# Expert outputs accumulated by DMA into one DRAM row per token, with the combine moved into the experts' block

## The chip, the cores and the metric

The kernel runs on one core of one Trainium2 chip. The metric is the device time of one launch in microseconds (us). In the profile the engines are PE (TensorE matmuls, PEld its weight loads), DVE (VectorE), ACT (ScalarE), POOL (GpSimd) and SP (SyncE, which only issues DMAs and waits). Line numbers (L762) are lines of the kernel's file; those of the changed kernel lie 2 to 40 lines behind those of the kernel before.

## What is computed

One transformer layer with adaptive layer norm over 4 batches of 1024 tokens, 128 features wide: causal linear attention with 16 heads, then a mixture of 8 experts, top 2 per token, 1024 slots per expert.

```python
x = x + ga * attention(layernorm(x) * (1 + ca) + sa)
h = layernorm(x) * (1 + cb) + sb
scores = softmax(h @ wg); gvals, gidx = top_k(scores, 2); gvals /= sum(gvals)
pos = place in the expert's queue (first choices of all tokens, then second); kept if pos < 1024
y[e] = gelu(disp[e] @ w1[e] + b1[e]) @ w2[e] + b2[e]
out = x + gb * sum_k(gvals[k] * y[gidx[k], pos[k]])
```

The gates `ga` and `gb` (one 128-vector per batch) are kept away from zero: `g = (2*(g >= 0) - 1) * max(abs(g), 0.25)`. A token whose two places were both past the limit gets no expert output.

## The kernel before

The program is four blocks, one behind the other: setup, attention, experts, combine.
**Setup** (L157 on) loads and splits the weights and makes the gates' raw values, `ga_b` and `gb_b` [128, 4*128] (DVE, L333).

**Attention** walks 32 chunks of 128 tokens in a software pipeline. Step c works on chunk c+1 (projections q, k, the feature projections pq, pk, and v), chunk c (scores, attend, state) and chunk c-1 (output projection, second norm, routing). Steps -2 to 3 and the last six are written out, the rest is a loop of two. In step -1 POOL runs `bound_gates` (L805 to L813), ten operations on 128x512 that put `ga_b` and `gb_b` to their bounded values; `gate_step` counts to 10. In step 0 DVE goes from the state mask (L755) straight to the sum of squares of q (L664), `exponent` of q (L673) and on. PE's `pk` projection (L423) of a step waits until DVE has taken both `pq` banks. In each step c >= 1 POOL forms `x2_now` (L855, L858), the residual after attention, and copies it into `x_sb` (L864); it also scatters the routed rows into the DRAM buffer `dispatched` (L842, indirect DMA). SP blanks `dispatched` at the block's start, loads the first experts' weights and zeroes `y_rows` with eight 512 KB DMAs (L909). POOL ends the block by waiting until its scatters have landed.

**Experts**: 16 groups of 4 tiles of 128 slots, two groups to an expert. For group g SP loads the region (L961), DVE merges (L1060), PE transposes (L1002), multiplies by w1 (L1011 to L1013), ACT does Gelu (L1029), PE multiplies by w2 (`down`, L993) two groups later, DVE adds the bias and multiplies by the slot weight (L1074, L1078), and POOL scatters the 4 tiles by indirect DMA (L975), 128 rows of 512 bytes each, into `y_rows` [8192, 128]. A token's first choice goes to row `token`, its second to row `4096 + token`, so that no two writes meet. DVE may write the buffer `y_sb[par]` again when the scatters of two groups before have landed (`y_stored0/1`).

**Combine**: SP loads `y_rows` back in eight DMAs of 512 KB (L1114), two per batch; DVE adds the two (L1130) and multiplies by the gate (L1132); POOL (for the last batch DVE, L1136) adds the residual (L1143); SP stores four times 512 KB (L1121) and waits for them.

Of the kernel before, what the change touches and what calls it, by code (L numbers as in the profile page):

```python
# [21 lines left out]
F32 = mybir.dt.float32  # L22
# [8 lines left out]
P = 128  # L31

def build(nc, x, omega, wq, wk, wv, wo, bo, wg, w1, b1, w2, b2, cond, wmod, out):
# [24 lines left out]
    y_rows = nc.dram_tensor("y_rows", [2 * N, D], F32, kind="Internal").ap()  # L59

    with ExitStack() as ctx:
# [37 lines left out]
        gb_b = sb("gb_b", [P, (B + 1) * D])  # L99
        bo_b = sb("bo_b", [P, D])  # L100
# [57 lines left out]
        def setup():  # L158
            with ExitStack() as tmp:
# [13 lines left out]
                with nc.Block() as block:  # L173
# [171 lines left out]
        def attention():  # L345
            with ExitStack() as tmp:
# [64 lines left out]
                with nc.Block() as block:  # L411
# [240 lines left out]
                    def _(dve):  # L652
                        def step(c, par):
# [146 lines left out]
                    def _(pool):  # L800
# [15 lines left out]
                        def step(c, par):  # L816
# [80 lines left out]
                    def _(sp):  # L897
# [18 lines left out]
        def experts():  # L916
            with ExitStack() as tmp:
# [17 lines left out]
                BODY = 2 * GPE  # L935

# [17 lines left out]
                with nc.Block() as block:  # L954
                    @block.sync
                    def _(sp):
# [10 lines left out]
                        on_groups(sp, step)  # L967

                    @block.gpsimd
                    def _(pool):  # L970
                        def scatter(g, par):
                            pool.wait_ge(sem("y_out"), g + 1)
                            apart(pool)
# [5 lines left out]
                        pool.wait_ge(sem("y_zeroed"), 16 * (2 * N // (P * BLANK)))  # L979
                        on_groups(pool, lambda g, j, e: scatter(g, j % 2))  # L980
                        for par in range(2):
                            pool.wait_ge(sem(f"y_stored{par}"), NG // 2 * 16 * GS)

                    @block.tensor
                    def _(pe):
                        def down(g, par, w):
# [3 lines left out]
                            pe.wait_ge(sem("y_out"), times(g - 1))  # L990
                            for t in range(GS):
                                for k in range(KH):
                                    mm = pe.matmul(psum[6 + par][:, t * D:(t + 1) * D], hidden[par][:, k, t * P:(t + 1) * P],  # L993
                                                   w2_sb[w][:, k, :], start=(k == 0), stop=(k == KH - 1))
                            mm.then_inc(sem("y_in"), 1)

                        def step(g, j, e):
# [6 lines left out]
                            if at_least(g, 2):  # L1004
                                down(g - 2, par, 1 - w)
                            pe.wait_ge(sem("rowsT_split"), g + 1)
# [8 lines left out]
                        down(NG - 2, 0, 1)  # L1015
# [23 lines left out]
                    def _(dve):  # L1039
# [7 lines left out]
                        def merge(g, j, par):  # L1047
# [11 lines left out]
                            for t in range(GS):  # L1059
# [6 lines left out]
                            dve.scalar_tensor_tensor(out=slot_id[j][:], in0=second[:, bass.ds(g * GS, GS)], scalar=float(N),  # L1066
                                                     in1=rows[par][:, :, D], op0=ALU.mult, op1=ALU.add).then_inc(sem("ids_ready"), 1)
# [31 lines left out]
                        y_out(NG - 1, 3, 1, E - 1)  # L1099
        experts()  # L1100

        def combine():
            with ExitStack() as tmp:
# [66 lines left out]
```

## Time and profile before

| | |
|---|---|
| median of 3 runs | 835.1 us (834.77 to 837.45) |
| profiled execution, its own time | 837.07 us |
| its span, first to last instruction | 835.3 us |
| mean granted TensorE clock | 0.947 of full |
| attention block, about | 25 us to 667 us |
| experts block, about | 673 us to 803 us |
| combine block, about | 809 us to 835 us |

Times in the rows are counted from the span's start. A row of the timeline gives start, duration, engine, line, operation, and in brackets how long the engine had been idle and what released it.

### The profile page before, as it was taken

Reading aid. Unit: us, or ns where it says so; the run is one execution under the profiler, and the core shown is the slowest. Engines: PE = TensorE matmul, PEld = TensorE weight load, DVE = VectorE, ACT = ScalarE, POOL = GpSimd, SP = SyncE. Lnnn points to the kernel's source line nnn. Section 1 sums busy time; section 2 is a strip of 40 time slices with the busy share of each in tenths; the row PEclk is TensorE's granted clock in tenths of the full one; section 3 lists DMA queues with packets and bytes.
Section 4 is the critical chain, followed back from the end, with each engine's and each line's share of the span. In section 5 each row is a group of like instructions: output and inputs, shape, how many; then the busy total and the mean of one; then the engine's idle time right before and its main releaser. Section 6 shows DMA issues by size and latency. Waiting matters only on the chain. (4 is left out here: it accounts for less than half of the span.)

```text
span 835.3 us, 25225 instructions
## 1 busy us (share of the span) xinstructions
PE 745.8 (89%) x9447; PEld 647.6 (78%) x9447; DVE 560.6 (67%) x1717; ACT 377.8 (45%) x733; POOL 341.5 (41%) x618
## 2 busy tenths in 40 slices
PE   6799999999999999999999999999998139999900
PEld 6578888888888888888888888888887129999900
DVE  5567777777777777777777777777775136666307
ACT  3454545545455554454555554545442024444300
POOL 2251344444443333444444333344444503555634
PEclk9899999999999999999999999999998559999965
DMA  8790000000000000000000000000000045464126
GB/s 251 314 352 2 9 8 9 8 6 6 8 12 6 6 6 6 6 6 6 6 6 10 10 6 6 6 6 8 8 9 16 13 116 139 143 174 117 52 89 237
DMA packets 43396, 46.08 MB, mean 55 GB/s; under 512 B 3901, under 2 KB 35809, under 8 KB 43353
## 3 DMA queue, kind: packets, MB, share of 16 engines
q1 hardware_dynamic: 35504, 34.53, 12.9%
q0 software_dynamic: 4096, 8.42, 3.0%
q10 hardware_dynamic: 3752, 2.56, 1.0%
q8 instruction: 27, 0.44, 0.2%
q14 instruction: 17, 0.13, 0.0%
HBM read 22.21 MB, written 23.36 MB: 55 GB/s over the span
## 5 line engine op out<-in xcount | busy, mean ns | idle before, releaser
L145 POOL TENSOR_TENSOR rs<-var,power 128x1 f32<-128x1 f32 x64 | 36.3, 567 | 253.8 <-DVE var L140 253.7
L975 POOL DMA_INDIRECT y_rows<-y_sb,row_id x64 | 62.6, 978 | 73.6 <-DVE y_sb L1078 57.2
L659 DVE TENSOR_TENSOR scores<-bank,causal 128x512 f32<-128x512 f32 x128 | 81.8, 681 | 0.0
L842 POOL DMA_INDIRECT dispatched<-h_cur,slot x64 | 67.1, 1048 | 23.1 <-issue 22.2
L449 PE MATMUL bank<-phiT_q,phiT_k 64*128 64x128 f32 x1024 | 74.4, 285 | 0.0
L477 PE MATMUL bank<-v_sb,scores 128*64 128x65 f32 x2048 | 74.2, 226 | 0.0
L449 PEld LDWEIGHTS bank<-phiT_q,phiT_k 64*128 64x128 f32 x1024 | 62.2, 188 | 10.7 <-issue 9.8
L685 DVE TENSOR_SCALAR den<-bank 128x4 f32<-128x4 f32 x128 | 17.5, 157 | 78.0 <-PE bank L477 78.0
L647 ACT COPY v_sb<-bank 128x512 f32<-128x512 f32 x64 | 37.5, 587 | 71.3 <-PE bank L425 67.9
L477 PEld LDWEIGHTS bank<-v_sb,scores 128*64 128x64 f32 x2048 | 65.2, 138 | 4.4
L556 PE MATMUL bank<-woT,attT 128*128 128x128 f32 x512 | 67.4, 286 | 0.6 <-ACT attT L623 0.6
L1029 ACT ACTIVATE hidden<-bank,b_col 128x512 f32<-128x512 f32 x64 | 43.8, 688 | 50.8 <-PE bank L1013 48.6
L556 PEld LDWEIGHTS bank<-woT,attT 128*128 128x128 f32 x512 | 61.2, 196 | 2.8 <-DVE taken L730 0.7
L636 ACT ACTIVATE h_full<-bank,sa_col,ca_col 128x128 f32<-128x128 f32 x32 | 14.6, 457 | 107.3 <-PE bank L568 107.3
L664 DVE TENSOR_REDUCE norm_q<-square_q 128x16 f32<-128x1024 f32 x32 | 39.1, 1220 | 30.7 <-ACT square_q L595 30.7
L993 PE MATMUL bank<-w_sb,hidden 128*128 128x128 f32 x512 | 59.6, 275 | 0.0
L993 PEld LDWEIGHTS bank<-w_sb,hidden 128*128 128x128 f32 x512 | 58.4, 192 | 0.1
L603 ACT ACTIVATE phi_q<-expo_q 128x1024 f32<-128x1024 f32 x32 | 33.8, 1058 | 46.2 <-DVE expo_q L673 46.2
L693 DVE TENSOR_TENSOR att<-bank,rden 128x256 f32<-128x256 f32 x128 | 48.4, 420 | 2.2
L595 ACT ACTIVATE square_q<-bank 128x512 f32<-128x512 f32 x64 | 38.3, 598 | 22.0 <-PE bank L425 19.9
L469 PE MATMUL bank<-state,phiT_q 64*64 64x65 f32 x2048 | 44.6, 224 | 2.5 <-DVE att L693 2.5
L673 DVE SCALAR_TENSOR_TENSOR expo_k<-norm_k,bank 128x512 f32<-128x512 f32 x64 | 41.1, 684 | 8.4 <-PE bank L425 8.4
(208 smaller groups left out, 1947.5 us busy)
## 6 DMA issues: line engine op xcount, KB each, us to landing
dispatched<-blank SPq DMA_DIRECT2D x16, 524.0 KB, 5.5
region<-dispatched SPq DMA_DIRECT2D x32, 262.0 KB, 3.3
y_rows<-blank SPq DMA_DIRECT2D x8, 512.0 KB, 7.8
y<-y_rows SPq DMA_DIRECT2D x8, 512.0 KB, 7.2
x_sb<-in_L_attn_x_dram SPq DMA_DIRECT2D x4, 512.0 KB, 7.8
w_nat<-in_L_ffn_w_dram SPq DMA_DIRECT2D x8, 256.0 KB, 4.5
out_dram<-x_sb SPq DMA_DIRECT2D x4, 512.0 KB, 3.2
w_sb<-in_L_ffn_w_dram ACTq DMA_DIRECT2D x6, 256.0 KB, 3.5
```

The lines of the kernel that those rows point to most:

```text
L449: mm = pe.matmul(psum[BANK[kind]][:, j * P:(j + 1) * P], phiT["k"][r, half * 4 + j, :], phiT["q"][r, half * 4 + j, :], start=True, stop=True)
L469: pe.matmul(psum[BANK[f"o{z}"]][t, j * VW:(j + 1) * VW], phiT["q"][r, 4 * g + j, t], state[par][r, 4 * g + j, :], start=(j == 0), stop=Fal ...
L477: mm = pe.matmul(psum[BANK[f"o{z}"]][r, j * VW:(j + 1) * VW], scores[:, (2 * g + z) * 4 + j, r], v_sb[par][:, 2 * (4 * g + j) + z, :], sta ...
L556: mm = pe.matmul(psum[7][:, 0:D], attT[:, t, :], woT[:, t, :], start=(t == 0), stop=(t == NP - 1))
L659: dve.tensor_tensor(scores[:, g * 4:g * 4 + 4, :], psum[BANK[f"a{g}"]][:].rearrange("p (h t) -> p h t", t=P), causal[:], ALU.mult).then_in ...
L664: dve.tensor_reduce(norm[k][:], square[k][:].rearrange("p (h d) -> p h d", d=DH), AX, ALU.add).then_inc(sem(f"norm_{k}_ready"), 1)
L673: ins = dve.scalar_tensor_tensor(out=expo[k][:, half * 512:(half + 1) * 512].rearrange("p (h m) -> p h m", m=M), in0=norm[k][:, half * 8:h ...
L693: dve.tensor_tensor(heads[:, z], o[:, :, 0:DH], rden[g][:, z, :].unsqueeze(2).to_broadcast([P, 4, DH]), ALU.mult)\
L842: pool.indirect_dma_start(out=dispatched[:, :], in_=h2_cur[par][:], in_offset=None, out_offset=bass.IndirectOffsetOnAxis(ap=slot[par][:, k ...
L975: pool.indirect_dma_start(out=y_rows[:, :], out_offset=bass.IndirectOffsetOnAxis(ap=row_id[par][:, t:t + 1].bitcast(U32), axis=0), in_=y_s ...
L993: mm = pe.matmul(psum[6 + par][:, t * D:(t + 1) * D], hidden[par][:, k, t * P:(t + 1) * P], w2_sb[w][:, k, :], start=(k == 0), stop=(k == ...
L1029: act.activation(hidden[par][:, k, :], psum[2 + k][:], ACT.Gelu, bias=b1_col[:, bass.ds(e * KH + k, 1)]).then_inc(sem(f"hid{k}_out"), 1)
```

## The change

1. `y_rows` has one row per token, [4096, 128]. It is no longer zeroed. In attention POOL writes `x_sb = x2_now * gb_inverse` in place of the copy, with `gb_inverse = 1/gb_b`, and after each batch's eighth chunk SP stores the batch's part of `x_sb` to `y_rows` (4 DMAs of 512 KB).
2. `gb_inverse` is computed by DVE in step 0 of attention, after a new wait for `gate_step` to reach 10; POOL waits for it in step 1.
3. The experts' scatters have `compute_op=ALU.add` and go to row `token` for both choices. Before the first scatter of each expert but the first, POOL waits until all earlier scatters have landed.
4. The last group is taken tile by tile: each tile of `down` goes to a bank of its own, with its own DVE steps, and the scatter of a tile waits for that tile. `down` of group 14 stands ahead of group 15's w1 products.
5. There is no combine block. At the end of the experts' block SP waits for the last scatters, loads four times 512 KB from `y_rows` into `x_sb`, DVE multiplies each by the gate, SP stores.
```diff
-    y_rows = nc.dram_tensor("y_rows", [2 * N, D], F32, kind="Internal").ap()
+    y_rows = nc.dram_tensor("y_rows", [N, D], F32, kind="Internal").ap()
+    y_v = y_rows.rearrange("(p c) d -> p c d", p=P)
-                with nc.Block() as block:
+                with nc.Block(no_gpsimd_drain=True) as block:
...
                             if isinstance(c, int) and c == 0:
                                 dve.wait_ge(sem("later_loads"), 16 * 6)
+                                dve.wait_ge(sem("gate_step"), 10)
+                                dve.reciprocal(gb_inverse[:, 0:B * D], gb_b[:, 0:B * D]).then_inc(sem("gates_inverted"), 1)
...
+                                if isinstance(c, int) and c == 1:
+                                    pool.wait_ge(sem("gates_inverted"), 1)
                                 apart(pool)
-                                pool.tensor_copy(xs, x2_now[:])
+                                pool.tensor_tensor(xs, x2_now[:], gb_inverse[:, bass.ds(b * D, D)], ALU.mult).then_inc(sem("x2_scaled"), 1)
...
-                        for i in range(2 * N // (P * BLANK)):
-                            sp.dma_start(y_rows[i * P * BLANK:(i + 1) * P * BLANK, :].rearrange("(p r) d -> p (r d)", p=P),
-                                         blank[0][:].rearrange("p r d -> p (r d)")[:, 0:BLANK * D]).then_inc(sem("y_zeroed"), 16)
+                        for b in range(B):
+                            sp.wait_ge(sem("x2_scaled"), (b + 1) * CPB)
+                            sp.dma_start(y_v[:, b * CPB:(b + 1) * CPB, :],
+                                         x_sb[:, b * CPB * D:(b + 1) * CPB * D].rearrange("p (c d) -> p c d", d=D)).then_inc(sem("y_begun"), 16)
...
+                        def scatter(g, j, e):
+                            par = j % 2
+                            if j % GPE == 0 and at_least(e, 1):
+                                for i in range(2):
+                                    pool.wait_ge(sem(f"y_stored{i}"), e * 16 * GS * GPE // 2)
...
                             for t in range(GS):
+                                if last:
+                                    pool.wait_ge(sem("tile_out"), t + 1)
                                 pool.indirect_dma_start(
...
-                                    in_=y_sb[par][:, t, :], in_offset=None, bounds_check=2 * N - 1, oob_is_err=False,
+                                    in_=y_sb[par][:, t, :], in_offset=None, bounds_check=N - 1, oob_is_err=False, compute_op=ALU.add,
                                 ).then_inc(sem(f"y_stored{par}"), 16)
...
+                        for par in range(2):
+                            sp.wait_ge(sem(f"y_stored{par}"), NG // 2 * 16 * GS)
+                        for b in range(B):
+                            sp.dma_start(x_sb[:, b * CPB * D:(b + 1) * CPB * D].rearrange("p (c d) -> p c d", d=D),
+                                         y_v[:, b * CPB:(b + 1) * CPB, :]).then_inc(sem(f"y_loaded{b}"), 16)
+                        for b in range(B):
+                            sp.wait_ge(sem("out_ready"), b + 1)
+                            sp.dma_start(out_v[:, b * CPB:(b + 1) * CPB, :],
+                                         x_sb[:, b * CPB * D:(b + 1) * CPB * D].rearrange("p (c d) -> p c d", d=D)).then_inc(sem("out_stored"), 16)
+                        sp.wait_ge(sem("out_stored"), 16 * B)
...
+                        for b in range(B):
+                            ys = x_sb[:, b * CPB * D:(b + 1) * CPB * D].rearrange("p (c d) -> p c d", d=D)
+                            dve.wait_ge(sem(f"y_loaded{b}"), 16)
+                            dve.tensor_tensor(ys, ys, gb_b[:, b * D:(b + 1) * D].unsqueeze(1).to_broadcast([P, CPB, D]),
+                                              ALU.mult).then_inc(sem("out_ready"), 1)
```

DVE's program at the turn from step -1 to step 0 of attention, in the kernel before (`h_lo` ends step -1, the mask of `state` begins step 0):

```order
L794 TENSOR_TENSOR h_lo<-h_full,h_hi 128x128
L755 TENSOR_SCALAR state<-state,keep 128x520
L664 TENSOR_REDUCE norm_q<-square_q 128x16
L664 TENSOR_REDUCE norm_k<-square_k 128x16
L673 SCALAR_TENSOR_TENSOR expo_q<-norm_q,bank 128x512 x2
```

The same place in the changed kernel:

```order
L798 TENSOR_TENSOR h_lo<-h_full,h_hi 128x128
L757 TENSOR_SCALAR state<-state,keep 128x520
L762 RECIPROCAL gb_inverse<-gb_b 128x512
L666 TENSOR_REDUCE norm_q<-square_q 128x16
L666 TENSOR_REDUCE norm_k<-square_k 128x16
L675 SCALAR_TENSOR_TENSOR expo_q<-norm_q,bank 128x512 x2
```

The reciprocal, with its wait for POOL's ten gate operations, stands ahead of everything that DVE does for step 0.

The last rows of PE in the kernel before, from the transposes of group 15 on:

```order
L1002 MATMUL bank<-ident,rows 128x128 x4
L993 MATMUL bank<-w_sb,hidden 128x128 x16
L1011 MATMUL bank<-rowsT_hi,w_hi 128x512
...
L1013 MATMUL bank<-rowsT_lo,w_hi 128x512
L993 MATMUL bank<-w_sb,hidden 128x128 x32
```

And in the changed kernel:

```order
L1035 MATMUL bank<-ident,rows 128x128 x4
L1023 MATMUL bank<-w_sb,hidden 128x128 x32
L1046 MATMUL bank<-rowsT_hi,w_hi 128x512
...
L1048 MATMUL bank<-rowsT_lo,w_hi 128x512
L1023 MATMUL bank<-w_sb,hidden 128x128 x16
```

Sixteen products of `down` (group 14) moved ahead of the twelve w1 products of group 15.

## Rows read from the trace of the kernel before

**Rows 1.** The page, part 1: busy time, share of the span, instructions.
```profile
PE 745.8 (89%) x9447; PEld 647.6 (78%) x9447; DVE 560.6 (67%) x1717; ACT 377.8 (45%) x733; POOL 341.5 (41%) x618
```

**Rows 2.** Timeline of the tail: last scatters, combine, last stores.
```profile
784.35 0.69 DVE L1078 TENSOR_TENSOR y_sb<-y_sb,slot_weight 128x512 f32<-128x512 f32 x1
...
785.90 0.97 POOL L975 DMA_INDIRECT y_rows<-y_sb,row_id  x1 [1.63 <-DVE y_sb L1078]
...
789.72 0.97 POOL L975 DMA_INDIRECT y_rows<-y_sb,row_id  x1 [0.30 <-issue]
...
792.22 0.97 POOL L975 DMA_INDIRECT y_rows<-y_sb,row_id  x1 [1.53 <-DVE y_sb L1078]
...
801.19 0.97 POOL L975 DMA_INDIRECT y_rows<-y_sb,row_id  x1 [0.30 <-issue]
809.20 4.16 SPq L1114 DMA_DIRECT2D y<-y_rows  x8
...
827.19 3.25 DVE L1132 TENSOR_TENSOR y<-y,gb_b 128x1024 f32<-128x1024 f32 x1
830.47 1.22 DVE L1136 TENSOR_TENSOR x_sb<-x_sb,y 128x1024 f32<-128x1024 f32 x1
```

**Rows 3.** The page, part 6: DMA issues, KB each, median us from issue to landing.
```profile
dispatched<-h_cur,slot POOLq DMA_INDIRECT x64, 2.4
y_rows<-y_sb,row_id POOLq DMA_INDIRECT x64, 2.2
```

**Rows 4.** Windows of the tail: stretch, us, busy time by engine, PE clock, DMA share, GB/s.
```profile
802.40:803.10 0.70, 0.00 (x0) 0.00 (x0) 0.00 (x0) 0.00 (x0) 0.00 (x0) 0.50 0.27 94
803.10:809.90 6.80, 0.00 (x0) 0.00 (x0) 0.00 (x0) 0.00 (x0) 0.00 (x0) 0.50 0.00 0
809.90:812.40 2.50, 0.00 (x0) 0.00 (x0) 0.00 (x0) 0.00 (x0) 0.00 (x0) 0.50 0.81 211
812.40:819.30 6.90, 0.00 (x0) 0.00 (x0) 4.41 (x3) 0.00 (x0) 2.34 (x1) 0.50 1.02 397
819.30:823.30 4.00, 0.00 (x0) 0.00 (x0) 3.93 (x4) 0.00 (x0) 1.62 (x1) 0.50 1.00 362
826.00:827.80 1.80, 0.00 (x0) 0.00 (x0) 1.76 (x3) 0.00 (x0) 1.70 (x1) 0.50 0.93 279
```

**Rows 5.** Timeline at the end of attention, and at the end of setup.
```profile
665.01 0.98 POOL L842 DMA_INDIRECT dispatched<-h_cur,slot  x1 [0.30 <-issue]
673.22 6.43 SPq L961 DMA_DIRECT2D region<-dispatched  x6
```
```profile
23.06 1.41 DVE L338 COPY woT<-bank 128x512 f32<-128x512 f32 x2
24.96 11.75 SPq L903 DMA_DIRECT2D dispatched<-blank  x11
```

**Rows 6.** Timeline of DVE and POOL in steps -1 and 0 of attention.
```profile
38.75 0.48 DVE L755 TENSOR_SCALAR state<-state,keep 128x520 uint32<-128x520 uint32 x1
42.80 1.22 DVE L664 TENSOR_REDUCE norm_q<-square_q 128x16 f32<-128x1024 f32 x1 [3.56 <-ACT square_q L595]
46.14 1.28 DVE L673 SCALAR_TENSOR_TENSOR expo_q<-norm_q,bank 128x512 f32<-128x512 f32 x2
```
```profile
52.27 1.28 POOL L813 TENSOR_TENSOR gb_b<-sgn,mag 128x512 f32<-128x512 f32 x1
```

**Rows 7.** Groups by line: the two reciprocals.
```profile
L304 DVE RECIPROCAL c_sig<-c_sig 4x128 f32<-4x128 f32 x1 | 0.9, 941 | 0.0
L688 DVE RECIPROCAL rden<-den 128x8 f32<-128x8 f32 x64 | 13.0, 203 | 2.2
```

**Rows 8.** Windows at the start of attention, columns as in rows 4.
```profile
22.60:27.70 5.10, 0.30 (x1) 0.14 (x1) 3.48 (x9) 0.80 (x2) 1.59 (x5) 0.94 0.38 155
27.70:33.90 6.20, 6.14 (x14) 4.69 (x15) 1.22 (x1) 2.39 (x4) 0.00 (x0) 0.50 1.02 411
47.70:54.20 6.50, 6.50 (x111) 5.39 (x110) 4.26 (x9) 3.22 (x5) 6.12 (x5) 1.00 1.07 388
```

**Rows 9.** Timeline of POOL's scatters, first group of all, then groups 1 and 2.
```profile
697.91 0.97 POOL L975 DMA_INDIRECT y_rows<-y_sb,row_id  x1 [31.92 <-DVE y_sb L1078]
```
```profile
709.18 0.97 POOL L975 DMA_INDIRECT y_rows<-y_sb,row_id  x1 [0.30 <-issue]
711.65 0.97 POOL L975 DMA_INDIRECT y_rows<-y_sb,row_id  x1 [1.50 <-DVE y_sb L1078]
```

More of the change, by code:

```diff
@@ L99, in build @@
         gb_b = sb("gb_b", [P, (B + 1) * D])
+        gb_inverse = sb("gb_inverse", [P, (B + 1) * D])
         bo_b = sb("bo_b", [P, D])
@@ L409, in live @@
                     return not isinstance(c, int) or 0 <= c + ahead < NCH
-                with nc.Block() as block:
+                with nc.Block(no_gpsimd_drain=True) as block:
                     @block.tensor
@@ L935, in experts @@
                 BODY = 2 * GPE
+                LAST_BANKS = (7, 0, 1, 6)
                 def on_groups(eng, step):
@@ L952, in exists @@
                     return not isinstance(e, int) or e < E
-                with nc.Block() as block:
+                with nc.Block(no_gpsimd_drain=True) as block:
                     @block.sync
@@ L969, in _ @@
+                        sp.wait_ge(sem("out_stored"), 16 * B)
                     @block.gpsimd
                     def _(pool):
-                        def scatter(g, par):
-                            pool.wait_ge(sem("y_out"), g + 1)
-                            apart(pool)
+                        def scatter(g, j, e):
[3 more added lines that the diff above has]
+                                    pool.wait_ge(sem(f"y_stored{i}"), e * 16 * GS * GPE // 2)
+                            last = isinstance(g, int) and g == NG - 1
+                            if not last:
+                                pool.wait_ge(sem("y_out"), g + 1)
+                                apart(pool)
@@ L978, in scatter @@
                                 ).then_inc(sem(f"y_stored{par}"), 16)
[L979 to L982, printed above, removed]
+                        pool.wait_ge(sem("y_begun"), 16 * B)
+                        on_groups(pool, scatter)
                     @block.tensor
@@ L990, in down @@
                             pe.wait_ge(sem("y_out"), times(g - 1))
+                            last = isinstance(g, int) and g == NG - 1
                             for t in range(GS):
+                                bank = LAST_BANKS[t] if last else 6 + par
+                                if bank == 6 and last:
+                                    pe.wait_ge(sem("y_out"), NG - 1)
                                 for k in range(KH):
-                                    mm = pe.matmul(psum[6 + par][:, t * D:(t + 1) * D], hidden[par][:, k, t * P:(t + 1) * P],
+                                    mm = pe.matmul(psum[bank][:, t * D:(t + 1) * D], hidden[par][:, k, t * P:(t + 1) * P],
                                                    w2_sb[w][:, k, :], start=(k == 0), stop=(k == KH - 1))
-                            mm.then_inc(sem("y_in"), 1)
+                                if last:
+                                    mm.then_inc(sem("tile_in"), 1)
+                            if not last:
+                                mm.then_inc(sem("y_in"), 1)
                         def step(g, j, e):
@@ L1005, in step @@
                                 down(g - 2, par, 1 - w)
+                            if isinstance(g, int) and g == NG - 1:
+                                down(NG - 2, 0, 1)
                             pe.wait_ge(sem("rowsT_split"), g + 1)
@@ L1065, in merge @@
                             apart(dve)
-                            dve.scalar_tensor_tensor(out=slot_id[j][:], in0=second[:, bass.ds(g * GS, GS)], scalar=float(N),
-                                                     in1=rows[par][:, :, D], op0=ALU.mult, op1=ALU.add).then_inc(sem("ids_ready"), 1)
+                            dve.tensor_copy(slot_id[j][:], rows[par][:, :, D])
                         def y_out(g, j, par, e):
@@ L1144, in build @@
-        combine()
+                        dve.wait_ge(sem("y_stored1"), (NG // 2 - 1) * 16 * GS)
+                        dve.tensor_copy(row_id[1][:], slot_id[3][:])
+                        for t in range(GS):
+                            dve.wait_ge(sem("tile_in"), t + 1)
+                            dve.tensor_tensor(y_sb[1][:, t, :], psum[LAST_BANKS[t]][:, t * D:(t + 1) * D], b2_b[:, (E - 1) * D:E * D],
+                                              ALU.add).then_inc(sem("tile_sum"), 1)
+                            dve.wait_ge(sem("tile_sum"), t + 1)
+                            dve.tensor_scalar(y_sb[1][:, t, :], y_sb[1][:, t, :], slot_weight[3][:, t:t + 1], None,
+                                              ALU.mult).then_inc(sem("tile_out"), 1)
```

41 lines of the change are left out of this document (removed).

## The prediction

> **What bounds the kernel now.** I read the busy shares first: PE is busy 89% of the span and no other engine over 67% [rows 1], so inside attention and experts PE sets the pace, and what the change does to POOL or the DMA queues counts only where PE is made to wait. The change touches the seams, so I then read the timelines there. Three stretches have PE idle: the end of attention, the end of experts with the combine behind it, and the start. At the end of experts POOL's scatters stand one behind the other, each 0.97 us of work 1.275 us after the one before, until the last is issued at 801.19 [rows 2]; it lands 2.2 us later [rows 3], at 803.4, and the DMA engines are idle from 803.1 on [rows 4]. SP issues the first combine load at 809.20 [rows 2]. So 5.8 us pass between landing and load in which nothing moves. At the end of attention it is the same: last scatter 665.01, landed at 667.4 by its 2.4 us [rows 3], next load at 673.22 [rows 5], again 5.8 us. 
>
> **The change part by part.**
>
> *The gate's reciprocal in step 0 (a cost that the change doesn't speak of).* DVE ends the state mask at 39.2 and would next need ACT's squares at 42.80 [rows 6]. Now it waits for POOL's tenth gate operation, which ends at 53.55 [rows 6], and POOL is not faster for it: its ten operations stand back to back before, too. Then comes a reciprocal of 128x512. Two rows size it: 8 elements per partition take 0.203 us, 128 take 0.941 [rows 7], so 6.15 ns per element, and 512 take 0.203 + 504 x 0.00615 = 3.3 us. DVE starts `norm_q` at 57.0 in place of 42.80. It then needs `norm_q`, `norm_k` (1.15 us apart) and the first half of the exponent (0.7): PE's `pk` projection, which ran at 47.7, can start at 60.05. PE has 6.5 us of work from there to the end of the step at 54.2, with no gap [rows 8]. Between 47.7 and 60.05 it stands idle. After 5 us with 0.3 us of work the granted clock was 0.50 of full (1.2 GHz instead of 2.4) for 6.2 us of work [rows 8]; I expect that again. I walked the step through with both: `pk` at half clock 60.05 to 62.7, transpose to 63.1, second scores to 65.3 (DVE's first masks end at 62.6 and don't delay them), the attend products at half and then full clock to 67.4, state 68.0, `v` 69.4. That is 15.2 us after 54.2, of which 0.7 is a wait for DVE that PE had there anyway and that is now covered: **+14.5 us**. If the clock does not fall, scores wait for the masks until 62.65, the step ends at 67.4, and the cost is 12.5; if all 6.5 us run at half clock, 16. PE is busy without a gap behind it, so nothing gives this back.
>
> The Trainium skill ("VectorE: DVE Perf Modes", section "First, the fixed hardware budget") says that the reciprocal is an iterative divide with a repeat count of 8; at its 0.96 GHz that is 8.3 ns an element, an estimate of 4.3 us for 512, and the sum below would be 1.0 us higher. The rows' 6.15 ns decide.
>
> *POOL's multiply for the copy.* The product of the same size takes 0.45 us against 0.29 for the copy. POOL waits in each step for DVE, so it counts once, in the last chunk, where POOL is the chain: **+0.2**.
>
> *Stores of x_sb, no zeroing.* Eight 512 KB writes at the start become four later ones, one at about 655 us, over before the last scatter at 665. PE did not wait for a DMA in these places: 0. Cover: POOL's first scatter of experts is at 697.91 [rows 9], 40 us after.
>
> *End of attention without drain.* **-5.3**. Bounds: 0, if something else fills the 5.8 us, and -5.8.
>
> *The accumulating scatter.* No row shows one. Two unknowns: a, by which it lands later than 2.2 us, and x, by which its descriptors take POOL longer than 0.97. For a: at least 0 (it can't be faster than the write that it contains); at most another 2.2, a whole plain transfer, for reading the rows first. I take 0.8, nearer to the lower end, since the 64 KB are the same and only one more trip to DRAM stands ahead of the write. For x: the 524-byte scatter of attention takes 1.03 on average, 0.06 more, so 0 to half of 0.97 (a third address for each row). I take 0, as the row count is what both plain scatters share. The Trainium skill ("DMA: Bandwidth & Descriptors", section "Latency and other measured facts") gives 0.2 us for an HBM access on average and 2 us at high load; with a = 0.2 the sum below would be 1.2 us lower. No run here shows it yet.
>
> *Waits at each expert.* Group 1's last scatter is issued at 709.18, lands at 711.38 + a, and the next group could start 0.86 us later (a DVE product ends at 785.04 and POOL's first scatter stands at 785.90 [rows 2]): 712.24 + a against 711.65 [rows 9]. The delay of 0.6 + a goes into the 2.5 us that POOL has free before each second group, so nothing adds up as long as a + 8x stays under 1.5: an expert costs POOL 8.9 + 2.2 + 0.86 = 12.0 us plus a + 8x, against PE's 13.5. Behind the waiting POOL only its own scatters queue; DVE needs a group's landing 13 us later. At the end it counts: the scatters of group 14 start at 789.72 + 2.2 + a + 0.86 = 792.78 + a instead of 792.22 [rows 2], and the very last lands later by a again: 0.6 + 2a = **+2.2**. The tile-wise last group and the moved `down` gain nothing, since POOL starts group 15 at about 798.7, when PE has been done for 4 us.
>
> *The tail.* Before: 803.4 to 835.3 is 31.9 us. Now SP waits for the landing itself and issues 0.1 us after it, at t0. As the old loads did, the first moves its 0.53 MB by t0+3.2 (2.5 us at 211 GB/s [rows 4], 0.7 after issue), lands at t0+4.0, its product takes 1.2 (the 3.25 us of the row [rows 2] are DVE beside POOL, which is out of it now), its store moves data from t0+6.0. By then 1.64 of 2.1 MB are loaded. Loads and stores share 362 GB/s for 2.5 us, then 1.64 MB of stores are left at 279 GB/s [rows 4], 5.9 us, and 0.8 for the last receipt: t0+15.2. Saved: 31.9 - 0.1 - 15.2 = **-16.6**, from no drain and barrier, half the loads, and one product in place of a sum, a product and a sum.
>
> **The sum**: 14.5 + 0.2 - 5.3 + 2.2 - 16.6 = **-5.0 us**. The profiled execution took 837.07 us, so 832.1 by its own time; against the median of the runs, 835.1, which lies 2.0 lower, **830.1 us**. A difference under 0.3%, 2.5 us, can't be told from none here.
>
> **The rivals.**
>
> *POOL becomes the bound of experts (slower).* If a + 8x passes 1.5, experts run at POOL's pace: from 697.91 the last landing is at 697.9 + 7 x (12.0 + a + 8x) + 11.1 + a + 8x = 793.0 + 8a + 64x. It passes the 805.6 of my line with a = 0.8 when x passes 0.1. With x = 0.3 it is 818.6, 13 us later, and the kernel takes 843 us. For it: 64 accumulating scatters, a third address per row, only 1.5 us of play per expert. Against it: both plain scatters have nearly one price. Chance 0.27, the one case that ends slower.
>
> *The stall at the start is smaller.* The clock holds, or POOL's operations run faster beside an idle DVE: 2 us less, and with a near 0 another 1.6: 826.5. Chance 0.15. Against it is the window at 27.7 with its 0.50.
>
> *The 5.8 us at attention's end are not the drain.* Then the flag does not do what it says there, +5.3: 835.4. For it: nothing in the trace names the drain. Against: the same 5.8 us stand behind both blocks that end in scatters, and 0.5 behind the one that doesn't. Chance 0.08.
>
> **The numbers.** My line 0.5, at 830.1, reaching from 827 to 833.5 by its bounds. Faster by over 0.3%: most of it and the smaller stall, 0.60. Same: the third rival and the upper edge of my line, 0.13. Slower: POOL's rival, 0.27. The range has to reach into that one: 825 to 845.
>
> **What would show it.** DVE idle from 39.2 to 53.6 in front of a reciprocal of 3.3 us; PE idle for 12 us at 48 and then at clock 0.50; SP's first region load within 1 us of the last dispatched scatter's landing; the landing of `y_rows` scatters at 2.2 + a and POOL's 0.97 unchanged; PE without gaps from expert 1 to 7; 15 us between the first reload and the end. I am wrong if the step at 40 us is not longer by over 10 us, or if groups of experts come more than 13.6 us per pair.

## The result, and the profile after

The changed kernel takes **865.7 us** (median of 8 runs, 865.58 to 866.75) against 834.9 for the kernel before (8 runs, 834.36 to 837.45): ratio 1.037, interval 1.0358 to 1.0381. It is 30.8 us slower where 5 faster was forecast, and lies outside the range of 825 to 845. The profiled execution took 866.9 us, its span is 865.2, 29.9 over that of before.

The page of the changed kernel, its busy shares (before: [rows 1]), the scatters' group, and the queue that POOL fills:

```profile
PE 753.4 (87%) x9447; PEld 651.9 (75%) x9447; DVE 554.5 (64%) x1719; ACT 378.1 (44%) x733; POOL 377.5 (44%) x615
...
L1003 POOL DMA_INDIRECT y_rows<-y_sb,row_id x64 | 101.7, 1588 | 67.6 <-DVE y_sb L1111 27.3
```
```profile
q0 software_dynamic: 11264, 8.42, 6.8%
```

POOL is busy 36 us more, and one group has more than all of it: 64 scatters at 1.59 us in the mean, 101.7 us, which were 0.98 and 62.6. The shares of the span hide it: 44% for 41% looks like nothing. All scatters on q0 made 4096 packets before and make 11264 now, with the same 8.42 MB. The 64 of `dispatched` are unchanged, so if one plain scatter is 32 packets, one that adds is 144.

The timeline of the changed kernel, POOL, SP and DVE at the seams and in the experts:

```profile
678.43 0.97 POOL L846 DMA_INDIRECT dispatched<-h_cur,slot  x1 [0.30 <-issue]
681.33 6.49 SPq L970 DMA_DIRECT2D region<-dispatched  x6
...
706.43 1.58 POOL L1003 DMA_INDIRECT y_rows<-y_sb,row_id  x1 [27.03 <-DVE y_sb L1111]
...
719.47 1.54 POOL L1003 DMA_INDIRECT y_rows<-y_sb,row_id  x1 [0.30 <-issue]
723.68 1.55 POOL L1003 DMA_INDIRECT y_rows<-y_sb,row_id  x1 [2.66 <-DMA y_rows<-y_sb,row_id]
...
741.21 1.94 POOL L1003 DMA_INDIRECT y_rows<-y_sb,row_id  x1 [2.67 <-DMA y_rows<-y_sb,row_id]
...
847.15 1.54 POOL L1003 DMA_INDIRECT y_rows<-y_sb,row_id  x1 [0.30 <-issue]
850.57 1.76 SPq L980 DMA_DIRECT2D x_sb<-y_rows  x4
854.48 2.48 DVE L1144 TENSOR_TENSOR x_sb<-x_sb,gb_b 128x1024 f32<-128x1024 f32 x2 [18.73 <-DMA x_sb<-y_rows]
855.74 5.09 SPq L984 DMA_DIRECT2D out_dram<-x_sb  x4
```

Laid beside [rows 2, 5, 9], these rows split the 29.9 us without a remainder:

| stretch | before | after | difference |
|---|---|---|---|
| start to last `dispatched` scatter | 665.01 | 678.43 | +13.4 |
| that scatter to SP's region load | 8.21 | 2.90 | -5.3 |
| region load to first `y_rows` scatter | 24.69 | 25.10 | +0.4 |
| **first to last `y_rows` scatter, issue** | **103.28** | **140.72** | **+37.4** |
| last scatter's issue to its landing | 2.2 | 3.35 | +1.15 |
| landing to end | 31.9 | 14.7 | -17.2 |

The last scatter lands at 847.15 + 3.35 = 850.5, and SP issues the first load 0.07 us later. From one expert's first scatter to the next one's it takes 17.25, 17.53, 20.25, 19.41, 18.66, 17.61 and 17.05 us, where the prediction named more than 13.6 as a sign of being wrong. One scatter takes the place of another by its group in the view of one line, the changed kernel's L1003:

```profile
L1003 POOL DMA_INDIRECT y_rows<-y_sb,row_id x64: 1537/1548/2028, 706.4 to 847.1; - x64
...
DMA to landing us min/median/max: 3.1/3.4/6.9
```

The waits of the changed kernel in 706 to 851 us, engine, what, line, on whom: us lost, times, longest:

```profile
ACT hidden L1063 <- PE bank L1048: 69.5, 16, 12.4
DVE row_id L1106 <- DMA y_rows<-y_sb,row_id: 55.9, 12, 8.3
...
POOL y_rows L1003 <- DMA y_rows<-y_sb,row_id: 14.3, 4, 5.3
PE bank L1046 <- DVE rowsT_lo L1121: 12.6, 6, 3.2
...
PE bank L1023 <- DVE y_sb L1111: 7.9, 2, 4.4
```

This is how a new bound shows. POOL waits for landings; DVE waits for landings too, because a buffer of `y_sb` is not free until its scatters are down; and PE waits for DVE. The experts of before had none of it. (Three more of POOL's seven waits for a landing, of 4.21, 2.48 and 2.55 us, stand in this view under "issue".) The windows of the two, before first and after second, show PE with its work of 96 us stretched over 145. It is busy 102 of them; the granted clock was 0.90 here and 0.98 before:

```profile
697.00:803.00 106.00, 96.41 (x694) 88.90 (x692) 55.56 (x155) 44.50 (x69) 62.58 (x64) 0.98 0.41 119
```
```profile
706.00:851.00 145.00, 101.86 (x692) 92.02 (x690) 56.92 (x160) 44.08 (x68) 101.66 (x64) 0.90 0.53 86
```

Not every landing takes 3.35 us. Of the last scatters of the first seven experts, those of the third, fourth and fifth landed after 5.8, 4.8 and 4.2 us, the others after 3.2 to 3.4. The longest, in the timeline of POOL, and the window behind it, in which SP's and ACT's loads for the next groups were moving:

```profile
754.64 1.54 POOL L1003 DMA_INDIRECT y_rows<-y_sb,row_id  x1 [0.30 <-issue]
761.46 1.96 POOL L1003 DMA_INDIRECT y_rows<-y_sb,row_id  x1 [5.28 <-DMA y_rows<-y_sb,row_id]
```
```profile
757.00:759.00 2.00, 2.00 (x20) 2.00 (x20) 0.00 (x0) 0.13 (x1) 0.00 (x0) 1.00 1.17 287
```

And the start of attention in the changed kernel, DVE and then PE, for [rows 6]:

```profile
38.63 0.48 DVE L757 TENSOR_SCALAR state<-state,keep 128x520 uint32<-128x520 uint32 x1
53.50 3.35 DVE L762 RECIPROCAL gb_inverse<-gb_b 128x512 f32<-128x512 f32 x1 [14.39 <-POOL gb_b L817]
56.77 1.16 DVE L666 TENSOR_REDUCE norm_q<-square_q 128x16 f32<-128x1024 f32 x1
```
```profile
46.93 0.69 PE L491 MATMUL bank<-v_sb,phi_k 128*64 128x65 f32 x16
59.70 0.80 PE L425 MATMUL bank<-wpk_hi,h_hi 128*128 128x512 f32 x1 [12.08 <-DVE expo_q L675]
```
Its windows, columns as in [rows 4]:
```profile
56.00:59.70 3.70, 0.00 (x0) 0.00 (x0) 3.70 (x5) 0.00 (x0) 0.00 (x0) 0.50 0.00 0
59.70:63.70 4.00, 4.00 (x15) 2.97 (x17) 3.81 (x9) 1.77 (x3) 0.57 (x1) 0.50 0.00 0
63.70:66.00 2.30, 2.30 (x80) 2.11 (x79) 1.60 (x4) 1.12 (x2) 0.00 (x0) 1.00 0.04 11
```

DVE stands idle for 14.4 us, then inverts; PE stands idle for 12.1, then works 4.0 us at the lower of its two clocks (1.2 GHz).

### The profile page after: what moved, and what is told of

It reads as the page before. It is cut to its first block and busy times, and to the rows that moved or that the text cites. A ratio compares the mean times of both kernels' runs of the same rounds, so it can differ in the third digit from the quotient of the medians.

```text
span 865.2 us, 25246 instructions
## 1 busy us (share of the span) xinstructions
PE 753.4 (87%) x9447; PEld 651.9 (75%) x9447; DVE 554.5 (64%) x1719; ACT 378.1 (44%) x733; POOL 377.5 (44%) x615
## 3 DMA queue, kind: packets, MB, share of 16 engines
q0 software_dynamic: 11264, 8.42, 6.8%
## 5 line engine op out<-in xcount | busy, mean ns | idle before, releaser
L1003 POOL DMA_INDIRECT y_rows<-y_sb,row_id x64 | 101.7, 1588 | 67.6 <-DVE y_sb L1111 27.3
L451 PEld LDWEIGHTS bank<-phiT_q,phiT_k 64*128 64x128 f32 x1024 | 62.6, 188 | 10.9 <-issue 10.0
L1023 PE MATMUL bank<-w_sb,hidden 128*128 128x128 f32 x512 | 62.2, 281 | 8.8 <-DVE y_sb L1111 7.9
L1023 PEld LDWEIGHTS bank<-w_sb,hidden 128*128 128x128 f32 x512 | 60.4, 197 | 9.5 <-issue 4.9
L638 ACT ACTIVATE h_full<-bank,sa_col,ca_col 128x128 f32<-128x128 f32 x32 | 14.6, 458 | 108.0 <-PE bank L570 108.0
```

Source lines behind the costliest of these rows:

```text
L451: mm = pe.matmul(psum[BANK[kind]][:, j * P:(j + 1) * P], phiT["k"][r, half * 4 + j, :], phiT["q"][r, half * 4 + j, :], start=True, stop=True)
L1003: pool.indirect_dma_start(out=y_rows[:, :], out_offset=bass.IndirectOffsetOnAxis(ap=row_id[par][:, t:t + 1].bitcast(U32), axis=0), in_=y_s ...
L1023: mm = pe.matmul(psum[bank][:, t * D:(t + 1) * D], hidden[par][:, k, t * P:(t + 1) * P], w2_sb[w][:, k, :], start=(k == 0), stop=(k == KH ...
```

## The experiments

The main theory: the 37 us are POOL's, in two parts, the longer issue of each scatter and the wait at each expert, which only becomes dear by the first. The rivals: contention in DRAM (the additions read and write the same rows), or the waits alone. Beside it stood the prices of the stall at the start and of the drain.

### The reciprocal out of the way

```diff
-                                dve.wait_ge(sem("gate_step"), 10)
-                                dve.reciprocal(gb_inverse[:, 0:B * D], gb_b[:, 0:B * D]).then_inc(sem("gates_inverted"), 1)
...
                             if back:
                                 state_add(1)
+                            if isinstance(c, int) and c == 0:
+                                dve.wait_ge(sem("gate_step"), 10)
+                                dve.reciprocal(gb_inverse[:, 0:B * D], gb_b[:, 0:B * D]).then_inc(sem("gates_inverted"), 1)
```

> The changed kernel with one edit: DVE waits for the gates and takes the reciprocal at the end of step 0 of attention, not at its start. Theory: the wait at the start of step 0 is worth all of the 13.3 us by which attention of the changed kernel is later than before (the last chunk's x2_now at 664.6 against 651.4), since PE is busy without a gap behind it. Then the span is 865.2 - 13 = 852, and the last scatter moves by the same 13. Rival 1: with the wait gone, POOL is late with x2 of chunk 0 in step 1 and part of the loss comes back: 855 to 860. Rival 2: the loss at the start is covered by the slower experts, so nothing of it shows at the end: 865.

852.6 us (2 runs, 851.0 and 854.2; ratio to before 1.0187, 1.0140 to 1.0235), 13.1 less than the changed kernel. DVE's timeline in it:

```profile
42.71 1.22 DVE L666 TENSOR_REDUCE norm_q<-square_q 128x16 f32<-128x1024 f32 x1 [3.56 <-ACT square_q L597]
...
56.21 3.34 DVE L801 RECIPROCAL gb_inverse<-gb_b 128x512 f32<-128x512 f32 x1
```

`norm_q` is back where it was [rows 6]. Chunk 0's `x2_now`, which closes the first steps, comes at 68.73; it was 68.71 before and 81.73 in the changed kernel. So the stall is 13.0 us, and by its place alone. The same 3.34 us of work cost nothing at the end of the step.

### Which part is the wait, which the reciprocal

The kernel before with the wait for the gates added and no reciprocal:

```diff
                                 dve.wait_ge(sem("later_loads"), 16 * 6)
+                                dve.wait_ge(sem("gate_step"), 10)
```

> The kernel before with one wait added: DVE in step 0 of attention waits until POOL's ten gate operations are done; no reciprocal. Theory: the 13.0 us of the changed kernel's attention are the wait and the reciprocal behind it one after the other; without the 3.35 us of the latter 9.7 us are left: 844.6. Rival: most of the 13 is PE at half clock after standing idle, which the wait alone brings in full and which the reciprocal does not change; then too 3.3 less, but PE at full clock in this run (if it stays idle for less time) would give 8 or less, 843.

845.7 us (4 runs; 1.0127, 1.0101 to 1.0152), 10.9 more than before.

```profile
52.89 1.22 DVE L664 TENSOR_REDUCE norm_q<-square_q 128x16 f32<-128x1024 f32 x1 [14.36 <-POOL gb_b L814]
```

DVE is released at 52.9 and goes straight on. Chunk 0's `x2_now` comes at 78.12, 9.4 us later than before, and the spans of the two profiled executions differ by 9.4 too; the 1.5 more between the medians have another source. So the wait is 9.4 of the 13.0 us, the reciprocal the other 3.6. The clock fell in this run too: 0.50 granted from 56 to 60 us, after PE had stood idle for 8.8. PE's `pk` starts 8.2 us later than before and the step ends 9.4 later, so the lower clock cost about 1.2 us here, and about 1.0 in the changed kernel (12.0 and 13.0).

### The scatter without the addition

```diff
-bounds_check=N - 1, oob_is_err=False, compute_op=ALU.add,
+bounds_check=N - 1, oob_is_err=False,
```

> The changed kernel with one edit: the experts' scatters write (no add). The waits at each expert stay. Left out: the residual and one of a token's two expert outputs (the later write of a row stays). Theory: the 1.55 us that POOL needs for each accumulating scatter and the landing 3.3 us after it make POOL the bound of experts. With plain scatters of 0.97 us landing after 2.2 us an expert costs POOL 12.0 us against 13.5 of PE, so experts take what they took before: last scatter issued at 847.1 - 37 = 810, span 828. Rival: the wait at each expert is the cause, whatever the scatter costs; then experts stay over 10 us longer than before and the span is over 838.

830.9 us (2 runs; 0.9928, 0.9899 to 0.9957). The view of its line L1003, and two rows of its timeline:

```profile
L1003 POOL DMA_INDIRECT y_rows<-y_sb,row_id x64: 969/972/1447, 707.0 to 812.5; - x64
```
```profile
718.27 0.97 POOL L1003 DMA_INDIRECT y_rows<-y_sb,row_id  x1 [0.31 <-issue]
722.93 0.97 POOL L1003 DMA_INDIRECT y_rows<-y_sb,row_id  x1 [3.69 <-DMA y_rows<-y_sb,row_id]
```

One argument of one call is worth 34.8 us. The waits stand in this kernel as in the changed one and cost it 2.2 us: 105.5 us from first scatter to last, against 103.3 before. All 2.2 come at the first expert, 15.93 us against 13.74; from there on the two kernels go at one pace.

From an expert's last scatter to the next one's first I had 2.2 + 0.86 = 3.06 us. At the first five experts it is 4.66, 4.33, 4.54, 4.06 and 5.14, at the last two 3.08:

```profile
787.65 0.97 POOL L1003 DMA_INDIRECT y_rows<-y_sb,row_id  x1 [0.30 <-DVE y_sb L1111]
790.73 0.97 POOL L1003 DMA_INDIRECT y_rows<-y_sb,row_id  x1 [2.11 <-issue]
```

Windows of such a stretch early and late, columns as in [rows 4]:

```profile
720.00:722.00 2.00, 2.00 (x16) 1.78 (x16) 0.00 (x0) 2.00 (x4) 0.00 (x0) 1.00 0.68 195
788.00:790.00 2.00, 2.00 (x18) 1.86 (x17) 0.08 (x1) 1.89 (x4) 0.62 (x1) 1.00 0.13 45
```

In the five long ones 135 to 195 GB/s were moving, in the two short ones 33 and 45, since SP and ACT had issued their last loads by then. The step from landing to POOL isn't what is longer: in the changed kernel it is 0.8 to 1.0 us at each expert, as predicted. So the landing takes longer where other loads are moving. The trace's packet records of q0 say the same: the last packet of the scatter that is waited for ends 2.6 to 3.6 us after its issue at the first five experts and 1.9 after it at the last two (in the kernel before 3.0 to 4.0 and 1.9). That it is these loads is read from the times; no run takes them away. With such a landing an expert costs POOL 8.9 + 4.1 to 5.1 us against PE's 13.5, so its play, the time that it has free in an expert, is close to nothing even at a scatter of 0.97 us.

### The addition without the waits

Adding scatters into 8192 rows, as before a row for each choice, so that no expert need wait:

```diff
-    y_rows = nc.dram_tensor("y_rows", [N, D], F32, kind="Internal").ap()
+    y_rows = nc.dram_tensor("y_rows", [2 * N, D], F32, kind="Internal").ap()
...
-                            if j % GPE == 0 and at_least(e, 1):
-                                for i in range(2):
-                                    pool.wait_ge(sem(f"y_stored{i}"), e * 16 * GS * GPE // 2)
```

> The changed kernel with accumulating scatters into two rows per token (8192 rows, as before, both halves begun by SP from x_sb), so the waits at each expert can go. Left out: the second choice, whose half is not loaded at the end. Theory: generation alone, 1.55 + 0.30 us for each of 64 scatters, is more than PE's pace: 63 x 1.85 = 116.6 us from first to last issue against 103.3 before and 140.7 in the changed kernel. So 24 us of the 37 belong to the waits behind a landing of 3.3 us, and 13 to generation: span about 841. Rival 1: the waits hardly matter and it is generation, over 855. Rival 2: landings, not POOL, set the pace (DMA engines busy with adding), then scatters come further than 1.85 us apart, over 850.

842.9 us (4 runs; 1.0080, 1.0060 to 1.0099).

```profile
L1002 POOL DMA_INDIRECT y_rows<-y_sb,row_id x64: 1537/1548/2064, 702.4 to 820.9; - x64
```

First to last scatter is 118.6 us. That is POOL's own sum: 63 steps of 1.576 (the mean of the 64; 1.548 is the median) and 0.30 behind each are 118.2. So even without a single wait POOL is the bound, at 14.8 us for an expert's eight against PE's 13.5. It costs 15.3 us over before, and the waits on top of it 22.1 (140.7 against 118.6): the 37.4 of the table. The waits that cost 2.2 with plain scatters cost ten times that behind adding ones: where POOL has no play left, each of them is paid in full. Seven waits of 4.21 us, in place of the 1.85 between two scatters, are 16.5 us, and the three late landings are about 5 more. In this run no row is added to twice, and the issue takes 1.548 us all the same, so rows that two experts share aren't what makes it long.

### What sets the price: bytes or rows

Adding scatters of rows of 256 bytes in place of 512, and adding scatters of 64 rows in place of 128:

```diff
-out=y_rows[:, :], ...
-in_=y_sb[par][:, t, :], ...
+out=y_rows.rearrange("n (h d) -> (n h) d", h=2), ...
+in_=y_sb[par][:, t, 0:D // 2], ...
```

> The changed kernel with accumulating scatters of 128 rows of 256 bytes (half the columns, into a view of y_rows with rows of half the width). Left out: half of each row, and most rows land elsewhere. Theory: POOL's time goes by the number of rows, as each row got a packet of its own (9216 packets of 64 accumulating scatters, 144 each, against 32 for a plain one): 1.55 us as with 512 bytes, span 865. Rival: it goes by bytes, then below 1.3 us each, span under 850.

```diff
-ap=row_id[par][:, t:t + 1] ... in_=y_sb[par][:, t, :]
+ap=row_id[par][0:64, t:t + 1] ... in_=y_sb[par][0:64, t, :]
```

> The changed kernel with accumulating scatters of 64 rows of 512 bytes each (partitions 0 to 63 only). Left out: the other half of each tile's outputs. Theory: POOL's time goes by rows and 256-byte rows took as long as 512-byte ones, so half the rows should take about half of what the rows cost: between 0.8 and 1.0 us for each scatter with a fixed part, experts at PE's pace again, span under 835. Rival: a fixed price of the accumulating form, whatever it carries: still over 1.4 us, span about 862.

The view of the scatter's line in the first and the second:

```profile
L1003 POOL DMA_INDIRECT y_rows<-y_sb,row_id x64: 1537/1548/2060, 706.8 to 847.5; - x64
```
```profile
L1003 POOL DMA_INDIRECT y_rows<-y_sb,row_id x64: 1398/1403/1881, 706.2 to 834.0; - x64
```

Half the bytes change nothing: 1.548 us, a landing of 3.3, 867.3 us (one run). With the run before, this takes contention in DRAM away as the cause of the longer issue: neither fewer bytes nor rows apart change it. It does not take away the late landings, which are here too (7.20, 5.58 and 5.22 us from last to first scatter at the third to fifth expert). But half the rows don't halve the price either, where I had expected 0.8 to 1.0 us: 1.403, and 853.6 us (one run). So I took the plain form with 64 rows as well, the same cut with the addition left out:

> The changed kernel with plain scatters of 64 rows of 512 bytes. Left out: the add, and half of each tile. It pairs with three runs: plain 128 rows 0.97 us, adding 128 rows 1.55, adding 64 rows 1.40. Theory: adding has a fixed price of some 0.5 us beside a small one per row, and the plain form the same small one per row: about 0.85 us for 64 plain rows. Rival: the plain form costs nearly nothing per row (0.95) and adding doubles the work for each row, of which the 0.15 between 64 and 128 adding rows is the part. Span in both cases near the 829.4 of the plain scatters with 128 rows.

```profile
L1003 POOL DMA_INDIRECT y_rows<-y_sb,row_id x64: 903/907/1422, 706.5 to 809.8; - x64
```

828.7 us (one run). The 0.907 us lie between the theory's 0.85 and the rival's 0.95, and each holds in part. A line through two points each: plain is 0.84 us and 1.0 ns a row (0.972 - 0.907 over 64 rows), adding 1.26 us and 2.3 ns a row. Of the 0.58 us that the addition costs a 128-row scatter, 0.42 are a price per instruction and 0.16 go with the rows. By this line one scatter for four tiles would pay the first part once instead of four times; that is an estimate, and no run shows it.

### The drain

The changed kernel with its drains back, and the kernel before without them:

```diff
-                with nc.Block(no_gpsimd_drain=True) as block:
+                with nc.Block() as block:
```

> The changed kernel with GpSimd's drain back at the end of each block. Theory: the drain is the 5.3 us between the last dispatched scatter's landing and SP's first region load; at the end of experts it now stands beside the stores, which are longer, so it costs nothing there. Span 865.2 + 5.3 = 870.5, SP's first region load at 686.6 instead of 681.3. Rival: the 5.3 us gained have another cause (no combine block, other code), then 865.

```profile
678.55 0.97 POOL L846 DMA_INDIRECT dispatched<-h_cur,slot  x1 [0.31 <-issue]
686.62 6.46 SPq L970 DMA_DIRECT2D region<-dispatched  x6
```

870.6 us (2 runs; 1.0402, 1.0372 to 1.0433). SP's load comes at 686.62, which was 681.33: 5.29 us, the size read from the trace. Nothing shows at the other ends: attention's last scatter stands at 678.55 against 678.43, so the one after setup, where POOL has long been idle, is free, and from the last `y_rows` scatter (850.47) to the end of the span (868.4) it is 17.9 us against 18.05.

```diff
-                with nc.Block() as block:
+                with nc.Block(no_gpsimd_drain=True) as block:
```

> The kernel before with one edit: its four blocks end without GpSimd's drain. Theory: the drain is 5.3 us at the end of attention (673.22 against the landing at 667.4 and a barrier of 0.5; putting it back into the changed kernel moved the same load by 5.3) and the same at the end of experts, where the combine load stands 5.8 us behind the last landing: 10.6 us less, 824.5. Rival: at the end of experts the 5.8 us have another part that stays, then 829.

```profile
661.96 0.98 POOL L842 DMA_INDIRECT dispatched<-h_cur,slot  x1 [0.30 <-issue]
664.73 6.41 SPq L961 DMA_DIRECT2D region<-dispatched  x6
...
792.33 0.97 POOL L975 DMA_INDIRECT y_rows<-y_sb,row_id  x1 [0.30 <-issue]
795.04 3.96 SPq L1114 DMA_DIRECT2D y<-y_rows  x8
```

824.3 us (4 runs; 0.9884, 0.9857 to 0.9910): 10.5 less, twice 5.3. Both gaps of 5.8 us between landing and load have gone to 0.4 and 0.5, together 10.7. The profiled execution is 14.0 us under that of before; the 3.0 us that the drains don't explain lie in attention, most of them in its last two chunks (see the last section).

### The version that keeps what pays

Of the change: the one block, no drain, the last group by tiles, `down` moved ahead. Not of it: the addition, its waits, the reciprocal. DVE alone does the combine, and the last batch is stored in halves.

```diff
-bounds_check=N - 1, oob_is_err=False, compute_op=ALU.add,
+bounds_check=2 * N - 1, oob_is_err=False,
...
+                            for k in range(2):
+                                sp.dma_start(y_in[k][b][:], y_v[:, k, b * CPB:(b + 1) * CPB, :]).then_inc(sem(f"y_loaded{b}"), 16)
...
+                            dve.tensor_tensor(y0, y0, y1, ALU.add).then_inc(sem("combine_step"), 1)
...
+                            for c0, c1 in PARTS:
+                                dve.tensor_tensor(xs, xs, y_in[0][b][:, c0 - b * CPB:c1 - b * CPB, :], ALU.add).then_inc(sem("out_ready"), 1)
```

> A candidate that takes from the change what gained and leaves what cost: no drains, combine in the experts' block, last group by tiles with group 14's down moved ahead; but plain scatters into two rows per token, no waits at experts, no reciprocal, x_sb as before. DVE alone does sum, product and residual (1.22 us each), the last batch leaves in two halves. Theory: against before 5.3 + 5.7 for the drains and the barrier, 1.2 because group 14's scatters start when group 13's are out and not at 792.2, 2.8 in the tail (DVE at 3.7 us a batch in place of 4.4), 0.9 for the halves: 16, so 819. Rival: the tail stays as long as it was (26 us from the first load), since both loads of all batches still have to come first: 823.

**820.2 us** (4 runs; 0.9826, 0.9808 to 0.9844), the fastest of all, and it beats both kernels.

```profile
792.48 0.97 POOL L994 DMA_INDIRECT y_rows<-y_sb,row_id  x1 [0.30 <-issue]
794.79 3.87 SPq L976 DMA_DIRECT2D y_in<-y_rows  x8
...
800.02 1.22 DVE L1136 TENSOR_TENSOR y_in<-y_in 128x1024 f32<-128x1024 f32 x1 [12.38 <-DMA y_in<-y_rows]
...
813.50 1.29 DVE L1144 TENSOR_TENSOR x_sb<-x_sb,y_in 128x512 f32<-128x512 f32 x2
```

This kernel has several edits at once, so its gain is told apart only by stretches: 5.4 us at the end of attention, 1.1 in the experts, 5.7 between the last landing and the load, and 3.0 in the tail. From load to end it takes 23.1 us, against 26.1 before [rows 2] with the same 4 MB to load. The changed kernel's 14.6 are 8.5 us shorter, and those 8.5 are about all that one row per token earns; its price is 38.6 us in the experts and, by the reciprocal, 13.0 at the start.

## Why the prediction was wrong

**The step that failed: x, taken at 0.** "I take 0, as the row count is what both plain scatters share", with bounds of 0 and 0.49. It measured 1.548 - 0.972 = 0.58 us, over the upper bound. That two plain scatters share a price said nothing of a form that no row showed, and the runs with 64 rows show that rows are the smaller part even of the plain price. A bound of half the plain price rested on three addresses in place of two; nothing limits a surcharge per instruction like that.

**The rival "POOL becomes the bound of experts" is what happened**, at a chance of 0.27, priced with x = 0.3. Its formula comes near, with x = 0.58 and a = 1.15, and in part by luck. An expert is 12.0 + 1.15 + 4.6 = 17.8 us by it; measured are 17.05 to 20.25, 18.25 in the mean. Two errors partly cancel. The landing counts from the start of the issue, so a has one x in it already and the formula counts that twice: without it an expert is 17.2, near those with a landing of 3.2 to 3.4 us (17.25, 17.53, 17.61, 17.05). And it knows no landing longer than 3.35 us, where three took 4.2 to 5.8. The last landing would come 8 x 1.15 + 64 x 0.58 - 0.4 = 45.9 us after 793.0, that is 838.9, or 35.5 later than before's 803.4, measured 38.6 (37.4 and 1.15). I had worked out that x = 0.1 decides, five times less than my own upper bound, and still gave the case 0.27 and ended the range at x = 0.3. A term with no row, multiplied by 64, should have set the range: at x = 0.49 the rival's line was 12 us further, 855.

**The waits**: +0.6 predicted. Measured 2.2 with plain scatters and 22.1 behind adding ones. The play of 1.5 us was mis-sized too: it stood on a landing of 2.2 us, which is the median of the landings that the profile of before shows, and those are of every second group, never of an expert's last scatter. In the run with plain scatters the wait at an expert was 4.06 to 5.14 us instead of 3.06 as long as other loads were moving. So x = 0.1 as the point where POOL becomes the bound was still too kind; there was hardly any play for x to use up.

**The landing, a**: I said 0.8, measured 1.15, of which 0.58 is POOL's own longer issue. From the end of POOL's instruction it went from 1.2 to 1.8 us, so the addition itself lands 0.6 later. The Trainium skill ("DMA: Bandwidth & Descriptors", section "Latency and other measured facts") gives 0.2 us for one HBM access on average and 2 us at high load; the 0.6 of the trace lie between the two. That they are a read ahead of the write is not shown by a run.

**The stall at the start**: +14.5 predicted, 13.0 measured. DVE's idle time (14.4 us), the reciprocal (3.3 predicted, 3.35 measured) and PE's gap (12.3 predicted, 12.1 measured) were right. The clock stood low for 4.0 us of work and not for 6.2: the example in [rows 8] was taken over whole, where it was only one instance. The Trainium skill ("VectorE: DVE Perf Modes", section "First, the fixed hardware budget") has a repeat count of 8, from which 4.3 us for the reciprocal is an estimate; the trace has 3.35 and does not bear it out.

**The multiply for the copy**: +0.2, measured 0.16 (0.454 us for 0.293). **The stores of x_sb**: nothing is seen of them, as said.

**The drain**: -5.3, measured -5.3 in this kernel, 5.29 with the drain back, and 10.7 at the two seams of the kernel before. That a gap of 5.8 us behind two blocks and of 0.5 behind the third was one thing held.

**The tail**: -16.6, measured -17.2: 14.6 us from the first load where I said 15.2. The reload of half the size, the product of 1.24 us without POOL beside it, and the overlap of loads and stores went as worked out.

So the terms that rested on a row were within 1.5 us, but for the landing at the experts' waits, where the 2.2 us did not hold beside other loads. The scatter's x, which had no row, carried the sign.

## What to carry to other kernels

When a change puts a new form of an instruction on an engine that has little play, work out from which surcharge that engine becomes the bound, and let the unknown price reach past it unless a row says otherwise. Where the instruction stands in a long series, as here 64 times, the range of its price sets the range of the forecast. And a median time to landing is not the one of the scatter that will be waited for, if other loads move beside that one. Removing traffic at the end (8.5 us) is poor pay for time on the engine that feeds the queue, while two small edits were worth more than that: moving a wait behind the work that it held up (13 us) and dropping a drain behind indirect scatters (5.3 us each).

## What the runs showed of the hardware that was not expected

- The adding scatter has its own price, mostly per instruction: 1.548 us for 0.972 at 128 rows, 1.403 for 0.907 at 64, the same for 256-byte rows. A plain one made 32 packets at either size, the adding one 144 at 128 rows and 80 at 64, so one for each row and 16 more.
- Other traffic stretches the landing of a scatter. From a plain one to the next that waited for it took 3.08 us with 33 to 45 GB/s moving, and 4.06 to 5.14 with 135 to 195. An adding one at an expert's end landed after 3.2 to 3.4 us at four experts, and after 5.8 where 287 GB/s were moving behind it.
- The granted clock at the end of attention falls at a moment that differs between runs. The last two chunks there were 15.0 us apart before and 15.2 in the changed kernel, but 12.6 to 12.7 in four of the experiments (the late reciprocal, the addition without waits, the kernel before without drains, and the version that keeps what pays). The window 645 to 650 of the kernel before, and of the one with the late reciprocal, in which the chunks up to there came at the same time within 0.02 us:

```profile
645.00:650.00 5.00, 4.39 (x22) 3.88 (x20) 1.55 (x12) 1.21 (x4) 0.04 (x1) 0.50 0.05 15
```
```profile
645.00:650.00 5.00, 2.25 (x18) 1.99 (x18) 1.86 (x12) 0.48 (x3) 1.78 (x5) 1.00 0.05 16
```

  The clock is 0.50 in one and 1.00 in the other. The executions of one kernel differ in the same way: of the four of the kernel before without drains, three had a mean granted clock of 0.958 to 0.960 and took 823.1 to 824.9 us, the fourth had 0.950 and took 827.5. So these 2.3 us are not taken as an effect of an edit, and a difference of 2 to 3 us between two medians of few runs may be no more than this; the prices above are those of the stretches. Why the clock falls earlier in one run stays open.
